# Attention scores in pairs of PSUM banks, exponentials of 1024, and maxima in two pairs around them

## The chip, the cores and the metric

The kernel runs on one core of one Trainium2 chip. The metric is the device time of one execution in microseconds (us), lower is better. TensorE is called PE here, VectorE DVE, ScalarE ACT, GpSimd POOL and SyncE SP, as in the profile.

## What is computed

Two layers, each of an attention and a feedforward part with adaptive normalisation. The change touches only the attention of layer 1, which the reference writes so (x is the residual stream, 4 batches of 2048 tokens with 256 channels; 16 heads of 16 channels):

```python
    def _L1_attn_ref(x, Wq, Wk, Wv, Wp, bp):
        B, G, C = x.shape
        H = NUM_HEADS
        hd = C // H
        scale = hd ** (-0.5)
        ...
        attn = jnp.einsum('bhqd,bhkd->bhqk', q, k) * scale
        attn = jax.nn.softmax(attn, axis=-1)
        o = jnp.einsum('bhqk,bhkd->bhqd', attn, v)
        o = o.transpose(0, 2, 1, 3).reshape(B, G, C)
        out = jnp.einsum('bgc,oc->bgo', o, Wp) + bp
        return out
```

## The kernel before

The program is a row of stages: modulation, attention and feedforward of layer 0, the projections of layer 1 (`project1`), then `attention1` and `feedforward1`. In `attention1` queries and keys come from DRAM as three bf16 parts each, so that a few bf16 matmuls make an fp32 product.

There are 64 heads (4 batches of 16, `HEADS`), and each runs through 16 tiles of 128 keys: a **slot** is one such tile with all 2048 queries of the head, 1024 slots in all (`SLOTS`). The softmax needs each query's greatest score ahead of its exponentials. So every score is computed twice:

- The **maxima**: 64 pieces a head, each one matmul of 128 queries by 512 keys (L1363, 48 rows of the array) into a bank of PSUM, and a reduction on DVE (L1254). After a head's 64th piece DVE reduces them to `top` (L1257), POOL splits that in two parts (`split_top`), PE turns it (L1401, the **turn**), ACT copies it to `topT` (L1337), and SP stores it by four DMAs as two more rows of the queries' operand `qb` (`load_top`).
- The **scores**: for each slot four groups of 512 queries (q = 0 to 3), each the sum of two matmuls, of 48 rows (L1389, "A") and of 50 rows with the maxima in it (L1395, "B"). ACT takes the exponential out of PSUM into `prob` (L1341), and `weigh` multiplies with the values and a column of ones (L1412, four matmuls, each shown as two instructions) and sums in one bank over the head's 16 slots. ACT copies the sums out at the head's end (`copy_out`, L1330).

The maxima run ahead of the scores: 92 pieces (`PROLOGUE`) come first, then four a slot, so that slots 0 to 1000 have four each and the last 23 have none. From the second batch on, 8 slots in a row of its second head also have a **product** (L1372, L1373: the output projection of the batch before, for 256 tokens), which DVE adds to x (L1261) and takes statistics of (L201, one or two a slot).

PSUM has 8 banks. Before: banks 0 to 3 are a ring for "units" (scores and turns, in the order of the list `UNITS`), bank 4 holds the sums of `weigh`, banks 5 to 7 are a ring of three for "steps" (maxima and products, numbered by `NUMBER`). Each engine's order is written out in Python and is fixed. A step waits until the step three before it has been read:

```python
                bank = ps[:, W_BANK + c % W_BANKS, :]
                if c >= W_BANKS:
                    step_read.ready(pe, c - W_BANKS)
```

A unit waits likewise for the unit four before it (`free_bank`). Two matmuls whose operands lie in rows 0 to 49 and in rows 64 to 113 (`half` 0 and 64) use different rows of the array and can run side by side. PE's order in slot g is: A, A, B, B for q = 0 and 1 of slot g + 1; A for q = 2, the first maximum, B, the second maximum; `weigh(g)`; a turn if there is one (once a head, at slot 11 of 16); A for q = 3, the third maximum, B, the fourth maximum; a product if there is one.

Of the kernel before, what the change touches and what calls it, by code (L numbers as in the profile page):

```python
# [1054 lines left out]
def attention1(core, qk_parts, v_rows):  # L1055
# [13 lines left out]
    S_BANKS, O_BANK, W_BANK, W_BANKS = 4, 4, 5, 3  # L1069
# [4 lines left out]
    def plan():  # L1074

        wide, turns, stats = ([[] for _ in range(SLOTS)] for _ in range(3))
        for k in range(PROLOGUE, HEADS * PIECES):
            wide[(k - PROLOGUE) // GB].append(("max", k // PIECES, k % PIECES))  # L1080
            if k % PIECES == PIECES - 1:
                turns[(k - PROLOGUE) // GB + TOP_AFTER].append(k // PIECES)
        for b in range(B - 1):
            for j in range(PRODUCTS):
                at = (b + 1) * H * TB + PRODUCT_AT + PRODUCT_EVERY * j
                wide[at].append(("product", b, j))
                for i in range(2):
                    stats[at + STATS_AFTER + i].append(b * TB + j * 2 + i)
        first = [("max", k // PIECES, k % PIECES) for k in range(PROLOGUE)]
        last = [("product", B - 1, j) for j in range(PRODUCTS)]  # L1090
        return first, wide, turns, stats, last

    FIRST, WIDE, TURNS, STATS, LAST_STEPS = plan()
    NUMBER = {step: i for i, step in enumerate(FIRST + sum(WIDE, []) + LAST_STEPS)}
    UNITS = [("turn", 0, 0)] + [("score", 0, q) for q in range(GB)]
    for g in range(SLOTS):
        ahead = [("score", g + 1, q) for q in range(GB) if g + 1 < SLOTS]
        UNITS += ahead[0:3] + [("turn", n, 0) for n in TURNS[g]] + ahead[3:4]
    UNIT = {unit: u for u, unit in enumerate(UNITS)}

    with ExitStack() as ctx:
# [22 lines left out]
        bp_all, bp_hi, bp_rest = sb("bp_all", [3, B, D]), sb("bp_hi", [3, B, D], BF16), sb("bp_rest", [3, B, D])  # L1124
# [7 lines left out]
        step_filled, step_read, top_ready, top_paired, units_in, units_out, pv_summed, o_copied, den_inverted, o_normed = (  # L1132
            tiles(n) for n in ("step_filled", "step_read", "top_ready", "top_paired", "units_in", "units_out", "pv_summed",
                               "o_copied", "den_inverted", "o_normed"))
# [6 lines left out]
        def _(sp):  # L1141
# [11 lines left out]
            def load_a(n):  # L1153
                r, done = n % A_RING, a_loaded[n % A_RING]
                if n >= A_RING:
                    units_in.ready(sp, UNIT["score", (n - A_RING) * TB + TB - 1, GB - 1])
# [7 lines left out]
            def load_b(n):  # L1164
                r, done = n % B_RING, b_loaded[n % B_RING]
                if n >= B_RING:
                    units_in.ready(sp, UNIT["score", (n - B_RING) * TB + TB - 1, GB - 1])
# [6 lines left out]
            def load_top(n):  # L1174
                units_out.ready(sp, UNIT["turn", n, 0])
                if n >= B_RING:
                    units_in.ready(sp, UNIT["score", (n - B_RING) * TB + TB - 1, GB - 1])
# [62 lines left out]
        def _(dve):  # L1240
# [8 lines left out]
            def step(kind, n, index):  # L1249
                c = NUMBER[kind, n, index]  # L1250
                bank = ps[:, W_BANK + c % W_BANKS, :]
                step_filled.ready(dve, c)
                if kind == "max":
                    step_read.done(dve.tensor_reduce(pieces[:, n % 2, index // GB, index % GB:index % GB + 1], bank, AX_X, ALU.max))  # L1254
                    if index == PIECES - 1:
                        step_read.ready(dve, c)
# [16 lines left out]
            for g in range(SLOTS):  # L1273
# [4 lines left out]
                for tile in STATS[g]:  # L1278
                    step_read.ready(dve, NUMBER["product", tile // TB, (tile % TB) // 2])
# [4 lines left out]
            for tile in range(T - TB, T):  # L1284
                step_read.ready(dve, NUMBER["product", tile // TB, (tile % TB) // 2])
# [4 lines left out]
        def _(pool):  # L1290
# [8 lines left out]
            def split_top(n):  # L1299
                top_ready.ready(pool, n)  # L1300
                if n >= 1:
                    units_in.ready(pool, UNIT["turn", n - 1, 0])
# [19 lines left out]
        def _(act):  # L1322
            for s in (units_out, o_copied):
# [20 lines left out]
            copy_out(HEADS - 1)  # L1344
# [3 lines left out]
        def _(pe):  # L1348
            for s in (step_filled, units_in, pv_summed):
# [26 lines left out]
            def free_bank(u):  # L1376
                if u >= S_BANKS:
                    units_out.ready(pe, u - S_BANKS)

            def score(g, q, part, half):  # L1380


                n, t, u = g // TB, g % TB, UNIT["score", g, q]
                to = ps[:, u % S_BANKS, :]
                keys, tokens = slice(t * P, (t + 1) * P), slice(q * GN, (q + 1) * GN)
                if part == 0:
                    free_bank(u)
                    rows, r = slice(half, half + A_ROWS), n % A_RING
                    pe.matmul(to, ka[rows, r, keys], qa[rows, r, tokens], start=True, stop=False)  # L1389
                else:  # L1390
                    rows, r = slice(half, half + B_ROWS), n % B_RING
                    if t == 0 and q == 0:
                        pe.wait_ge(b_loaded[r], (n // B_RING + 1) * B_LOAD)
                        pe.wait_ge(top_in, (n + 1) * TOP_LOAD)
                    units_in.done(pe.matmul(to, kb[rows, r, keys], qb[rows, r, tokens], start=False, stop=True))  # L1395

            def turn(n):
                u = UNIT["turn", n, 0]
                top_paired.ready(pe, n)
                free_bank(u)  # L1400
                units_in.done(pe.transpose(ps[0:2 * TB, u % S_BANKS, 0:P], top_pair[:, :, :].rearrange("p a t -> p (a t)"),  # L1401
                                           core.ident[:, :]))

            def weigh(g):
                n, t = g // TB, g % TB
                units_out.ready(pe, UNIT["score", g, GB - 1])
# [11 lines left out]
            turn(0)  # L1418
            for q in range(0, GB, 2):
                for part in range(2):  # L1420
                    score(0, q, part, 0)
                    score(0, q + 1, part, 64)
            for g in range(SLOTS):
                beside = [one for one in WIDE[g] if one[0] == "max"]
                if g + 1 < SLOTS:
                    for part in range(2):
                        score(g + 1, 0, part, 0)
                        score(g + 1, 1, part, 64)
                for part in range(2):
                    if g + 1 < SLOTS:  # L1430
                        score(g + 1, 2, part, 0)
                    for one in beside[part:part + 1]:
                        step(*one, half=64)
                weigh(g)
                for n in TURNS[g]:
                    turn(n)
                for part in range(2):
# [408 lines left out]
```

## Time and profile before

| | us |
|---|---|
| runs: median (lowest to highest) of 3 | 4358.36 (4357.23 to 4363.04) |
| the profiled execution, its own time | 4364.2 |
| its span in the profile | 4362.4 |
| busy in the span: PE, DVE, ACT, POOL | 3985.4, 3836.2, 2851.4, 548.6 |
| busy on L1254 (reductions), L1341 (exponentials) | 2542.9, 2117.3 |
| busy on L1363, L1389, L1395, L1412 (PE) | 1344.0, 1170.3, 1163.2, 1093.3 |

All sums below are made against the profiled execution, which took 5.8 us more than the median. The busy time of PE is the time in which at least one matmul was under way; instructions overlap there, and also on DVE and ACT, where the next starts before the one before has ended. So a stage is read by the distance between starts, not by busy shares.

### The profile page before, as it was taken

What the parts mean: (1) busy time and instruction counts of PE and PEld (TensorE: products, weight loads), DVE (VectorE), ACT (ScalarE), POOL (GpSimd) and SP (SyncE); (2) the same over time, 40 slices, a digit from 0 to 9 for tenths busy, and PEclk for the clock granted to TensorE, in tenths of its full rate; (3) what the DMA queues carried; (4) which work ended last, traced back from release to release, by engine and by line L of the source; (5) the groups of instructions that cost most, each with busy time, mean ns of one, the idle gap of its engine ahead of it and who ended that gap; (6) DMA issues with size and microseconds to landing.
All of it is one profiled execution on the core that took longest, in us unless ns stands there. A gap on an engine that the chain in (4) does not pass through costs nothing. (4 is left out here: it accounts for less than half of the span.)

```text
span 4362.4 us, 73343 instructions
## 1 busy us (share of the span) xinstructions
PE 3985.4 (91%) x25404; PEld 1560.5 (36%) x25404; DVE 3836.2 (88%) x6655; ACT 2851.4 (65%) x5590; POOL 548.6 (13%) x627
## 2 busy tenths in 40 slices
PE   7777567979999999999999999999999996799998
PEld 4544224622222223222223322222322222455555
DVE  6766785679999998999999999999899992899998
ACT  4443565718888886888887788888688883333333
POOL 1222333400000000000000000000000000333332
PEclk9888667969999999999999999999999998899999
DMA  3000002521221221122222121221122121000000
GB/s 118 1 0 0 0 0 88 189 80 40 63 55 51 63 55 51 47 60 58 53 59 56 47 56 53 61 57 52 45 61 58 52 53 33 8 14 15 13 14 16
DMA packets 268536, 206.85 MB, mean 47 GB/s; under 512 B 177195, under 2 KB 229169, under 8 KB 267188
## 3 DMA queue, kind: packets, MB, share of 16 engines
q1 hardware_dynamic: 268212, 202.71, 16.7%
q8 instruction: 181, 2.97, 0.3%
q14 instruction: 143, 1.17, 0.1%
HBM read 142.32 MB, written 59.24 MB: 46 GB/s over the span
## 5 line engine op out<-in xcount | busy, mean ns | idle before, releaser
L1254 DVE TENSOR_REDUCE a_pieces<-ps 128x1 f32<-128x512 f32 x4096 | 2542.9, 683 | 58.8 <-PE ps L1363 50.1
L1341 ACT ACTIVATE a_prob<-ps 128x512 f32<-128x512 f32 x4096 | 2117.3, 604 | 471.6 <-PE ps L1395 471.4
L1363 PE MATMUL ps<-a_ka,a_qa 48*128 48x512 bf16 x4096 | 1344.0, 387 | 22.7 <-DMA a_ka<-qk_parts 21.7
L1389 PE MATMUL ps<-a_qa,a_ka 48*128 48x512 bf16 x4096 | 1170.3, 380 | 14.1 <-ACT a_prob L1341 14.1
L1395 PE MATMUL ps<-a_qb,a_kb 50*128 50x512 bf16 x4096 | 1163.2, 378 | 3.5 <-DMA a_qb<-a_topT 3.5
L1412 PE MATMUL ps<-a_prob,a_vh 128*32 128x512 f32 x8192 | 1093.3, 606 | 0.7 <-ACT a_prob L1341 0.7
L1389 PEld LDWEIGHTS ps<-a_qa,a_ka 48*128 48x128 bf16 x4096 | 291.2, 94 | 987.1 <-ACT a_prob L1341 849.2
L1363 PEld LDWEIGHTS ps<-a_ka,a_qa 48*128 48x128 bf16 x4096 | 310.1, 94 | 366.7 <-DVE a_pieces L1254 240.0
L1395 PEld LDWEIGHTS ps<-a_qb,a_kb 50*128 50x128 bf16 x4096 | 292.4, 95 | 240.8 <-issue 5.1
L1759 PE MATMUL ps<-f_w_gu,f_xT 128*128 128x512 f32 (+1 forms) x768 | 334.9, 573 | 32.4 <-ACT f_xT L1586 32.4
L1303 POOL CAST a_top_hi<-a_top 128x16 bf16<-128x16 f32 x64 | 12.6, 197 | 2322.0 <-DVE a_top L1257 2322.0
L1412 PEld LDWEIGHTS ps<-a_prob,a_vh 128*32 128x32 f32 x8192 | 161.2, 108 | 255.0 <-ACT a_prob L1341 229.6
L1605 ACT ACTIVATE f_hT<-ps 128x512 f32<-128x512 f32 x64 | 38.2, 597 | 287.1 <-PE ps L1770 287.1
L1781 PE MATMUL ps<-f_w_gated,f_hT 128*128 (+3 forms) x768 | 193.4, 394 | 2.1 <-ACT f_hT L1608 2.0
L1759 PEld LDWEIGHTS ps<-f_w_gu,f_xT 128*128 128x128 f32 x768 | 137.7, 192 | 160.6 <-issue 95.9
L1781 PEld LDWEIGHTS ps<-f_w_gated,f_hT 128*128 128x128 f32 (+1 forms) x768 | 136.6, 190 | 62.7 <-issue 24.9
L1708 POOL TENSOR_TENSOR f_hq<-f_ht,f_scale 128x704 f32<-128x704 f32 x64 | 88.7, 1386 | 395.6 <-DVE f_ht L1465 390.7
L782 DVE SCALAR_TENSOR_TENSOR f_gT<-f_relu,f_w,f_gT 128x512 f32<-128x512 f32 x112 | 109.8, 981 | 11.7
L941 DVE TENSOR_TENSOR p_rest<-ps,p_parts 128x512 f32<-128x512 f32 x64 | 42.7, 684 | 85.0 <-ACT p_parts L998 85.0
L1039 PE MATMUL ps<-p_hT,p_w_qk 128*128 128x512 f32 x256 | 113.2, 595 | 0.0
L733 PE MATMUL ps<-a_mix,a_qT 128*128 128x136 f32 x256 | 68.6, 368 | 45.0 <-DVE a_qT L548 36.5
L871 PE MATMUL ps<-f_w_gated,f_gT 128*128 (+1 forms) x128 | 62.2, 580 | 48.7 <-DVE x L789 44.9
(210 smaller groups left out, 3673.5 us busy)
## 6 DMA issues: line engine op xcount, KB each, us to landing
qk_parts<-p_parts SPq DMA_DIRECT2D x64, 384.0 KB, 2.9
a_qb<-qk_parts SPq DMA_DIRECT2D x128, 192.0 KB
a_kb<-qk_parts SPq DMA_DIRECT2D x384, 64.0 KB
a_qa<-qk_parts SPq DMA_DIRECT2D x128, 128.0 KB
a_ka<-qk_parts SPq DMA_DIRECT2D x128, 128.0 KB
o_rows<-a_o_raw SPq DMA_DIRECT2D x64, 256.0 KB, 13.4
x<-in_L_attn_x SPq DMA_DIRECT2D x4, 2048.0 KB, 15.0
v_rows<-p_v SPq DMA_DIRECT2D x16, 512.0 KB, 3.8
```

What stands on the lines that cost most here:

```text
L733: pe.matmul(out_ps[j % 2][:, c, :], qT[:, p, c, j * P:(j + 1) * P], mix[:, c, :], start=True, stop=True)
L782: relu_used.done(dve.scalar_tensor_tensor(gT[:, q % 2, :], relu[:, j, :], w2[:, j:j + 1], gT[:, q % 2, :], ALU.mult, ALU.add))
L1039: ins = pe.matmul(ps[:, 2 + i, :], w_qk[:, c, i * P:(i + 1) * P], hT[:, q % 2, c, :], start=(c == 0), stop=(c == C - 1))
L1254: step_read.done(dve.tensor_reduce(pieces[:, n % 2, index // GB, index % GB:index % GB + 1], bank, AX_X, ALU.max))
L1341: units_out.done(act.activation(prob[:, g % 2, q, :], ps[:, u % S_BANKS, :], ACT.Exp, scale=0.25))
L1363: ins = pe.matmul(bank, qa[rows, r, t * P:(t + 1) * P], ka[rows, r, key:key + GN], start=True, stop=True)
L1389: pe.matmul(to, ka[rows, r, keys], qa[rows, r, tokens], start=True, stop=False)
L1395: units_in.done(pe.matmul(to, kb[rows, r, keys], qb[rows, r, tokens], start=False, stop=True))
L1412: ins = pe.matmul(ps[32 * q:32 * q + 32, O_BANK, :], vh[:, n % 2, t, :], prob[:, t % 2, q, :], start=(t == 0), stop=(t == TB - 1))
L1708: h_quant.done(pool.tensor_tensor(blocks(hq[:, p, :]), blocks(ht[:, p, :]), by_block(scale[:, p, :]), ALU.mult))
L1759: ins = pe.matmul(gu_ps[p][:, a:e], xT[:, p, c, :], w_gu[:, c, a:e], start=(c == 0), stop=(c == C - 1))
L1781: ins = pe.matmul(ps[:, 7, D:2 * D], hT[0:k, p, c, :], w_gated[0:k, b, c, :], start=(c == 0), stop=(c == FC - 1))
```

## The change

It does five things in `attention1`; the other stages are untouched.

1. The scores use banks 0 and 1 as one pair and 2 and 3 as another. `score(g, pair)` issues A, A, B, B for two groups of 512 queries, and one exponential of 128x1024 reads both banks. The pair waits for the same pair's exponential of the slot before.
2. The maxima stand in two pairs: the first two behind the first pair of scores, the other two behind the second. Each pair uses both halves of the rows.
3. `weigh(g)` comes behind all of these.
4. The turn is now a step: it takes a bank of the ring of three, stands behind `weigh`, and its reader is ACT. Since two engines read steps, `READ` numbers the steps for each, and DVE passes over turns.
5. `copy_out` stands ahead of the slot's exponentials. `bp_all` and `bp_rest` are now views of `over`.

```diff
-        wide, turns, stats = ([[] for _ in range(SLOTS)] for _ in range(3))
+        wide, stats = ([[] for _ in range(SLOTS)] for _ in range(2))
+        turns = []
...
-                turns[(k - PROLOGUE) // GB + TOP_AFTER].append(k // PIECES)
+                turns.append(((k - PROLOGUE) // GB + TOP_AFTER, k // PIECES))
...
+        for g, n in turns:
+            wide[g].append(("turn", n, 0))
+        first = [("max", k // PIECES, k % PIECES) for k in range(PROLOGUE)] + [("turn", 0, 0)]
...
-            for u, (kind, g, q) in enumerate(UNITS):
-                units_in.ready(act, u)
                 if kind == "turn":
-                    if g >= 2:
-                        act.wait_ge(top_in, (g - 1) * TOP_LOAD)
-                    units_out.done(act.activation(topT[:, g % 2, :], ps[0:2 * TB, u % S_BANKS, 0:P], ACT.Copy))
-                    continue
-                if q == 0 and g >= 2:
-                    pv_summed.ready(act, g - 2)
-                units_out.done(act.activation(prob[:, g % 2, q, :], ps[:, u % S_BANKS, :], ACT.Exp, scale=0.25))
-                if g % TB == 0 and q == 1 and g >= TB:
+                    if n >= 2:
+                        act.wait_ge(top_in, (n - 1) * TOP_LOAD)
+                    step_out.done(act.activation(topT[:, n % 2, :], ps[0:2 * TB, W_BANK + c % W_BANKS, 0:P], ACT.Copy))
+
+            def weights(g):
+                for pair in range(2):
+                    if g >= 2 and pair == 0:
+                        pv_summed.ready(act, g - 2)
+                    pairs_in.ready(act, 2 * g + pair)
+                    pairs_out.done(act.activation(prob[:, g % 2, 2 * pair:2 * pair + 2, :], ps[:, 2 * pair:2 * pair + 2, :],
+                                                  ACT.Exp, scale=0.25))
+
+            for one in FIRST:
+                step(*one)
+            weights(0)
+            for g in range(SLOTS):
+                if g % TB == 0 and g >= TB:
                     copy_out(g // TB - 1)
+                if g + 1 < SLOTS:
+                    weights(g + 1)
+                for one in WIDE[g]:
+                    step(*one)
...
                 if c >= W_BANKS:
-                    step_read.ready(pe, c - W_BANKS)
-                if kind == "max":
+                    before = STEPS[c - W_BANKS]
+                    if reader(before) == "act":
+                        step_out.ready(pe, READ[before])
+                    else:
+                        step_read.ready(pe, READ[before])
+                if kind == "turn":
+                    top_paired.ready(pe, n)
+                    ins = pe.transpose(bank[0:2 * TB, 0:P], top_pair[:, :, :].rearrange("p a t -> p (a t)"), core.ident[:, :])
+                elif kind == "max":
...
+            def score(g, pair):
+
+
+                n, t = g // TB, g % TB
+                keys = slice(t * P, (t + 1) * P)
+                if g >= 1:
+                    pairs_out.ready(pe, 2 * (g - 1) + pair)
+                for j in range(2):
+                    q, rows, r = 2 * pair + j, slice(64 * j, 64 * j + A_ROWS), n % A_RING
+                    pe.matmul(ps[:, q, :], ka[rows, r, keys], qa[rows, r, q * GN:(q + 1) * GN], start=True, stop=False)
...
+                for j in range(2):
+                    q, rows, r = 2 * pair + j, slice(64 * j, 64 * j + B_ROWS), n % B_RING
+                    ins = pe.matmul(ps[:, q, :], kb[rows, r, keys], qb[rows, r, q * GN:(q + 1) * GN], start=False, stop=True)
+                pairs_in.done(ins)
...
                 beside = [one for one in WIDE[g] if one[0] == "max"]
-                if g + 1 < SLOTS:
-                    for part in range(2):
-                        score(g + 1, 0, part, 0)
-                        score(g + 1, 1, part, 64)
-                for part in range(2):
+                for pair in range(2):
                     if g + 1 < SLOTS:
-                        score(g + 1, 2, part, 0)
-                    for one in beside[part:part + 1]:
-                        step(*one, half=64)
+                        score(g + 1, pair)
+                    for j, one in enumerate(beside[2 * pair:2 * pair + 2]):
+                        step(*one, half=64 * j)
                 weigh(g)
-                for n in TURNS[g]:
-                    turn(n)
-                for part in range(2):
-                    if g + 1 < SLOTS:
-                        score(g + 1, 3, part, 0)
-                    for one in beside[2 + part:3 + part]:
-                        step(*one, half=64)
```

Two places show the order of the instructions. The first is PE in a plain slot. Before (L1363 is a maximum, L1389 and L1395 are A and B, L1412 is `weigh`; the rows run from one `weigh` to the next):

```order
L1412 MATMUL ps<-a_prob,a_vh 32x512 x4
L1389 MATMUL ps<-a_qa,a_ka 128x512
L1363 MATMUL ps<-a_ka,a_qa 128x512
L1395 MATMUL ps<-a_qb,a_kb 128x512
L1363 MATMUL ps<-a_ka,a_qa 128x512
L1389 MATMUL ps<-a_qa,a_ka 128x512 x2
L1395 MATMUL ps<-a_qb,a_kb 128x512 x2
L1389 MATMUL ps<-a_qa,a_ka 128x512
L1363 MATMUL ps<-a_ka,a_qa 128x512
L1395 MATMUL ps<-a_qb,a_kb 128x512
L1363 MATMUL ps<-a_ka,a_qa 128x512
L1412 MATMUL ps<-a_prob,a_vh 32x512 x4
```

Now, in the changed kernel, from one `weigh` (L1437) to the next, with the maxima as L1398 and A and B as L1420 and L1426:

```order
L1437 MATMUL ps<-a_prob,a_vh 32x512 x4
L1420 MATMUL ps<-a_qa,a_ka 128x512 x2
L1426 MATMUL ps<-a_qb,a_kb 128x512 x2
L1398 MATMUL ps<-a_ka,a_qa 128x512 x2
L1420 MATMUL ps<-a_qa,a_ka 128x512 x2
L1426 MATMUL ps<-a_qb,a_kb 128x512 x2
L1398 MATMUL ps<-a_ka,a_qa 128x512 x2
L1437 MATMUL ps<-a_prob,a_vh 32x512 x4
```

Behind `weigh` there stood an A and a maximum; now there stand four score matmuls ahead of the first maximum, and all four maxima of a slot lie between two `weigh`s in the order 1, 2, 3, 4, where they lay as 3, 4, 1, 2.

The second place is ACT at the end of a head. Before (L1337 is the turn's copy, L1341 the exponentials, L1330 the copy of the sums):

```order
L1337 ACTIVATE a_topT<-ps 32x128
L1341 ACTIVATE a_prob<-ps 128x512 x15
L1330 ACTIVATE a_o_raw<-ps 128x512
L1341 ACTIVATE a_prob<-ps 128x512 x49
L1337 ACTIVATE a_topT<-ps 32x128
```

Now (L1352, L1359 and L1342 in their places):

```order
L1352 ACTIVATE a_topT<-ps 32x128
L1359 ACTIVATE a_prob<-ps 128x1024 x8
L1342 ACTIVATE a_o_raw<-ps 128x512
L1359 ACTIVATE a_prob<-ps 128x1024 x24
L1352 ACTIVATE a_topT<-ps 32x128
```

A head has 32 exponentials in place of 64, and the copy of the sums has moved from between the second and the third exponential of the next head's first slot to a place behind all of that slot's.

## Rows read from the trace of the kernel before

**Rows 1.** Windows: stretch, length, busy us of each engine, TensorE clock, DMA

```profile
909.00:970.00 61.00, 56.85 (x104) 9.73 (x102) 60.30 (x101) 2.88 (x5) 0.61 (x3) 0.50 0.20 51
...
1490.00:1750.00 260.00, 256.80 (x1954) 81.76 (x1950) 242.87 (x409) 198.32 (x387) 7.96 (x19) 1.00 0.20 53
```

**Rows 2.** Timeline of one slot: start us, us, engine, line, what, idle before

```profile
2004.99 0.39 PE L1363 MATMUL ps<-a_ka,a_qa 48*128 48x512 bf16 x1
...
2005.43 0.38 PE L1389 MATMUL ps<-a_qa,a_ka 48*128 48x512 bf16 x2
...
2005.63 2.06 ACT L1341 ACTIVATE a_prob<-ps 128x512 f32<-128x512 f32 x4 [0.43 <-PE ps L1395]
2005.65 0.38 PE L1395 MATMUL ps<-a_qb,a_kb 50*128 50x512 bf16 x2
...
2006.17 0.39 PE L1363 MATMUL ps<-a_ka,a_qa 48*128 48x512 bf16 x1
...
2006.48 1.06 PE L1412 MATMUL ps<-a_prob,a_vh 128*32 128x512 f32 x8
...
2007.48 0.39 PE L1363 MATMUL ps<-a_ka,a_qa 48*128 48x512 bf16 x1
```

**Rows 3.** Timeline of DVE within that slot

```profile
2005.42 0.69 DVE L1254 TENSOR_REDUCE a_pieces<-ps 128x1 f32<-128x512 f32 x1
```

**Rows 4.** Who waited for L1254: us in total, times

```profile
  PEld ps L1363: 240.0, 1010
```

**Rows 5.** Timeline of a product slot, PE, ACT and DVE

```profile
1722.34 1.13 PE L1372 MATMUL ps<-a_w_gated,a_oT 128*128 128x256 f32 x4
...
1724.88 0.39 PE L1389 MATMUL ps<-a_qa,a_ka 48*128 48x512 bf16 x2
...
1725.52 0.60 ACT L1341 ACTIVATE a_prob<-ps 128x512 f32<-128x512 f32 x1 [2.68 <-PE ps L1395]
...
1725.55 0.37 PE L1363 MATMUL ps<-a_ka,a_qa 48*128 48x512 bf16 x1
...
1725.85 0.64 PE L1412 MATMUL ps<-a_prob,a_vh 128*32 128x512 f32 x4
...
1726.25 2.47 DVE L1254 TENSOR_REDUCE a_pieces<-ps 128x1 f32<-128x512 f32 x4
...
1727.08 0.38 PE L1363 MATMUL ps<-a_ka,a_qa 48*128 48x512 bf16 x1
...
1727.58 1.13 PE L1372 MATMUL ps<-a_w_gated,a_oT 128*128 128x256 f32 x4
```

**Rows 6.** Timeline of DVE in the prologue: 64 pieces of head 0

```profile
909.42 38.36 DVE L1254 TENSOR_REDUCE a_pieces<-ps 128x1 f32<-128x512 f32 x64 [7.08 <-PE ps L1363]
```

**Rows 7.** Line L1014 of `project1`: ns min/median/max, first and last start

```profile
L1014 ACT ACTIVATE p_v<-ps x16: 1023/1026/1030, 720.1 to 887.2; 128x1024 f32<-128x1024 f32 x16
```

**Rows 8.** Timeline of PE at a turn

```profile
2002.28 0.28 PE L1401 MATMUL ps<-ident,a_top_pair 128*32 128x128 f32 x1
2002.49 0.09 PEld L1389 LDWEIGHTS ps<-a_qa,a_ka 48*128 48x128 bf16 x1
```

**Rows 9.** Groups of lines, ACT, from 973 to 1362 us

```profile
L1341 ACT ACTIVATE a_prob<-ps 128x512 f32<-128x512 f32 x613 | 316.5, 604 | 62.3 <-PE ps L1395 62.3
```

**Rows 10.** Timeline of ACT at the end of a head

```profile
1254.93 0.60 ACT L1330 ACTIVATE a_o_raw<-ps 128x512 f32<-128x512 f32 x1 [0.42 <-PE ps L1412]
```

**Rows 11.** Who waited for POOL's L1305: us in total, times

```profile
  PE ps L1401: 9.6, 7
```

**Rows 12.** Timeline of PE in the tail, slots without maxima

```profile
3616.35 1.07 PE L1412 MATMUL ps<-a_prob,a_vh 128*32 128x512 f32 x8
...
3618.76 1.06 PE L1412 MATMUL ps<-a_prob,a_vh 128*32 128x512 f32 x8
```

**Rows 13.** Timeline of PE in the first slot, at the lower clock

```profile
971.63 1.79 PE L1412 MATMUL ps<-a_prob,a_vh 128*32 128x512 f32 x8
973.35 0.39 PE L1389 MATMUL ps<-a_qa,a_ka 48*128 48x512 bf16 x1
```

More of the change, by code:

```diff
@@ L1088, in plan, with reader @@
                     stats[at + STATS_AFTER + i].append(b * TB + j * 2 + i)
-        first = [("max", k // PIECES, k % PIECES) for k in range(PROLOGUE)]
+        for g, n in turns:
+            wide[g].append(("turn", n, 0))
+        first = [("max", k // PIECES, k % PIECES) for k in range(PROLOGUE)] + [("turn", 0, 0)]
         last = [("product", B - 1, j) for j in range(PRODUCTS)]
[L1091 to L1099, printed above, removed]
+        return first, wide, stats, last
+    FIRST, WIDE, STATS, LAST_STEPS = plan()
+    def reader(step):
+        return "act" if step[0] == "turn" else "dve"
+    STEPS = FIRST + sum(WIDE, []) + LAST_STEPS
+    NUMBER = {step: i for i, step in enumerate(STEPS)}
+    READ = {}
+    for by in ("dve", "act"):
+        READ.update({one: i for i, one in enumerate(one for one in STEPS if reader(one) == by)})
     with ExitStack() as ctx:
@@ L1155, in load_a @@
                 if n >= A_RING:
-                    units_in.ready(sp, UNIT["score", (n - A_RING) * TB + TB - 1, GB - 1])
+                    pairs_in.ready(sp, 2 * ((n - A_RING) * TB + TB - 1) + 1)
                 q, k = part(0, n), part(1, n)
@@ L1166, in load_b @@
                 if n >= B_RING:
-                    units_in.ready(sp, UNIT["score", (n - B_RING) * TB + TB - 1, GB - 1])
+                    pairs_in.ready(sp, 2 * ((n - B_RING) * TB + TB - 1) + 1)
                 q, k = part(0, n), part(1, n)
@@ L1174, in load_top @@
             def load_top(n):
-                units_out.ready(sp, UNIT["turn", n, 0])
+                step_out.ready(sp, READ["turn", n, 0])
                 if n >= B_RING:
-                    units_in.ready(sp, UNIT["score", (n - B_RING) * TB + TB - 1, GB - 1])
+                    pairs_in.ready(sp, 2 * ((n - B_RING) * TB + TB - 1) + 1)
                 for at in (0, 64):
@@ L1249, in step @@
             def step(kind, n, index):
+                if reader((kind, n, index)) == "act":
+                    return
                 c = NUMBER[kind, n, index]
@@ L1278, in _ @@
                 for tile in STATS[g]:
-                    step_read.ready(dve, NUMBER["product", tile // TB, (tile % TB) // 2])
+                    step_read.ready(dve, READ["product", tile // TB, (tile % TB) // 2])
                     tile_stats(order, core, [tile])
@@ L1284, in _ @@
             for tile in range(T - TB, T):
-                step_read.ready(dve, NUMBER["product", tile // TB, (tile % TB) // 2])
+                step_read.ready(dve, READ["product", tile // TB, (tile % TB) // 2])
                 tile_stats(order, core, [tile])
@@ L1301, in split_top @@
                 if n >= 1:
-                    units_in.ready(pool, UNIT["turn", n - 1, 0])
+                    step_filled.ready(pool, NUMBER["turn", n - 1, 0])
                 order(pool.tensor_copy(top_hi[:, :], top[:, :]))
@@ L1322, in _ @@
         def _(act):
[L1323 removed]
+            for s in (step_out, pairs_out, o_copied):
                 s.start(act)
@@ L1374, in step @@
                 step_filled.done(ins)
[L1376 to L1395, printed above, removed]
@@ L1404, in weigh @@
             def weigh(g):
                 n, t = g // TB, g % TB
-                units_out.ready(pe, UNIT["score", g, GB - 1])
+                pairs_out.ready(pe, 2 * g + 1)
                 if t == 0:
```

37 lines of the change are left out of this document (19 added, 18 removed).

## The prediction

> **What bounds the kernel now.** I read the page first, to see that the attention of layer 1 is by far the longest stage and that neither TensorE (PE), VectorE (DVE) nor ScalarE (ACT) is idle much in it; then the table of windows, which shows that the stage runs at the full TensorE clock of 2.4 GHz (granted 1.00, against 0.50 in the prologue of maxima before it) [rows 1]; then the timeline of one slot, since the stage is 1024 slots of one 128-key tile each, and 1001 of them carry four maxima. In the rows of the old kernel, A is the first scores' matmul (L1389), B the second (L1395), "maximum" the matmul L1363 with the reduction L1254 that reads it, and "values" the eight instructions of L1412.
>
> The reader is to see a loop of 2.49 us that closes through VectorE. The slot's third maximum starts on PE at 2004.99 [rows 2]; its reduction starts 0.43 later and takes 0.69 [rows 3]; 0.06 after its end the next slot's second maximum starts, at 2006.17, because it is three steps later in a ring of three banks. The weight load before it waits for DVE, once in nearly every slot: 1010 times [rows 4]. The values follow 0.31 later, at 2006.48, and 1.00 after that the third maximum of the next slot starts, at 2007.48 [rows 2]. So 1.18 + 0.31 + 1.00 = 2.49. The profile puts the wait ahead of the values down to ACT, but in a product slot, where ACT had stood idle for 2.68 and had nothing to deliver, the same step from maximum to values took 0.30 [rows 5]; ACT is therefore not in the loop, or only level with it.
>
> Two floors lie under the loop. DVE alone reads 64 pieces in 38.36 us, 0.60 a piece [rows 6]: 2.39 a slot. PE issues a pair on the two halves of its rows every 0.22 (2005.43 to 2005.65) [rows 2]; six such steps, 0.09 more before the values (0.31 less 0.22) and the values' 1.00 make 2.41.
>
> **The change, part by part.** The slot now reads A A, B B (first pair of banks), maxima 1 and 2, A A, B B (second pair), maxima 3 and 4, values.
>
> *The fourth maximum.* Three banks still hold four maxima, so the fourth waits for the reduction of the first of its own slot. From a maximum's matmul to the matmul three steps later costs the 1.18 above when DVE is free, and here it is: the slot before gave it its last piece long ago (below). Before, the waiting stretch began straight behind the values. Now A A, B B stand between the values and the first maximum: 2 x 0.22 = 0.44 more inside the loop. The score steps of the second pair (0.44) and maximum 3 run inside the 1.18 and cost nothing. New slot: 0.44 + 1.18 + 0.31 + 1.00 = 2.93, against 2.49: +0.44. With t = 0 at the first A, maximum 1 starts at 0.44, its reduction runs 0.87 to 1.56, maximum 4 starts at 1.62, the values at 1.93. DVE reads the four at a pace of 0.60 from 0.87, the last from 2.67 to 3.36, and the next slot's first is ready at 3.80. DVE has 0.44 idle, so nothing hides there. 1001 x 0.44 = **+440 us**.
>
> *Exponentials of 1024.* The trace has none. Nearest is a copy of 1024 from PSUM, 1.03 [rows 7]; the ends are two exponentials end to end, 2 x 0.60 = 1.21, and the same at the present pace of 0.49 ((2.06 - 0.60) / 3), 0.97 [rows 2]. I take 1.03. The first pair is full at 0.64, so ACT works from 0.64 to 1.67 and then to about 2.6, or to 3.1 at the dear end; PE wants that second pair's banks at 2.93 + 0.66 = 3.59. Cost nothing at either end: the cover is the wait for maximum 4. If that wait were gone, PE's turn would be 2.41 and even 1.21 a pair would then about fill ACT.
>
> *The turn* takes 0.21 of PE once a head now (2002.28 to 2002.49) [rows 8]. It does so behind the values too, in a step bank. Its bank is that of maximum 2, read by 2.15; ACT reads it in its idle time, SP's load of it follows as before, POOL's next split waits for the same instruction. Change 0.
>
> *Head ends.* In 389 us the stage ran 613 / 4 = 153.25 slots, 2.54 each [rows 9]: 0.045 over a plain slot, 0.7 a head, of which 0.21 is the turn. The rest is the copy of the sums, which waits 0.42 for the values and then pushes the exponentials [rows 10], and the reduction to the top on a full DVE. Now ACT has over 1 us free, copies at 0.1 to 0.7 of a slot and is needed at 1.93; DVE's 0.44 takes the top. 0.47 x 63 heads = **-29**. Seven turns waited for POOL, 9.6 us in all [rows 11]; the eleven slots ahead of a turn grow by 4.8 us, so these waits of 1.4 go: **-10**.
>
> *Product slots* (24). One lasts 5.24 now (1722.34 to 1727.58), closed through DVE: the product takes 2.54 of PE, and behind the product's addition and two statistics the first maximum read starts 1.37 after the slot's first A (1724.88 to 1726.25) [rows 5]. New: 1.37 + 0.69 + 0.06 = 2.12 to maximum 4, + 0.31 + 1.00 + 2.54 = 5.97. The first three of a batch come earlier in the statistics (5.48, 5.48, 5.65), and two slots behind it carry 0.65 more. That is 23.6 over plain slots a batch, against 8 x 2.75 = 22: 3 x 1.6 = **+5**.
>
> *Tail.* 23 slots without maxima take 2.41 (3616.35 to 3618.76) [rows 12]. In pairs PE needs 4 x 0.22 + 0.09 + 1.00 = 1.97, and the exponentials' chain makes it about 2.1: **-7**. First slot and the small buffers laid into another: under 1.
>
> The sum is 440 - 29 - 10 + 5 - 7 = +399. The profiled execution took 4364.2 (its span 4362.4), giving 4763; the median of the runs shown is 4358.4, 5.8 lower, giving **4758**.
>
> *The clock.* PE will stand idle 0.30 in each slot (1.32 to 1.62), where it has one gap of under 0.1 now. In the trace PE kept 1.00 through product slots that have a gap of 0.28 (1727.08 + 0.22 to 1727.58) [rows 1, 5], and stood at 0.50 in the prologue, where it waited for DVE at each piece. I take no change of clock. The Trainium skill (TensorE: Matmul & The Clock Gate, "A second HAM failure mode: psum-queue depth-cycling") says that a kernel which pauses shortly between groups of matmuls as it cycles PSUM banks can swing between the two clocks. By it the sum would not be +399 but a good deal more; it is the second rival below.
>
> **The rivals.** *Faster: the ring does not bind.* If maximum 4 found its bank free when PE reaches it at 1.10, the slot would be PE's 2.41, level with DVE's 2.39: 1001 x -0.08 = -80, with -29, -10, -7 and about -7 in the product slots: 4225. For it speak both floors, and that the pairs use both halves of the rows throughout. The point from which it decides is the time from the first maximum's matmul to the free bank: under 0.66, where the rows show 1.18. Only a wait aimed at another step could do that, and the code's is on the step three before. Chance 0.04; a result between, near no change, 0.02.
>
> *Slower still: the clock falls.* At 1.2 GHz the values take 1.72 (971.63 to 973.35) [rows 13]; if the other steps of PE double, A A, B B take 0.88, the step to the values 0.6, and maximum to maximum about 1.4. That is 4.6 a slot, +1.67. A tenth of the slots gives +167, 4925; all of them, over 6400. Against it speaks the product slot's gap at full clock. By the skill's rule named above this would happen; the trace so far does not agree. Chance 0.05.
>
> *A wait in ACT's place.* If an exponential of 1024 took over 1.47, ACT's two would be longer than 2.93 and set the slot: at 1.6 it would be 3.2, +0.27 a slot, 5030. No row is near that [rows 2, 7]. Chance 0.02.
>
> **How the numbers follow.** The forecast has 0.87. Its own error is some 0.03 a slot in the three steps of the loop, 30 us, and 15 in the small terms; a reduction that starts later beside a full second pair, or a slightly longer step to the values, adds to the upper end. Range 4690 to 4830. Over 0.2% (9 us) is what a measurement of this kernel can tell from no change. Faster 0.04, within 0.2% 0.02, slower 0.94.
>
> **What would show it.** Right: first values to next values 2.93 in plain slots; the weight load of the fourth maximum waiting 0.3 for DVE about 1000 times, hence some 300 us of wait on that line; DVE idle 0.4 a slot ahead of the first reduction; exponentials of 1.03, ACT's share falling; the granted clock still 0.99 or 1.00; product slots near 6.0; tail slots near 2.1; no turn waiting for POOL. Wrong: values 2.4 apart with DVE full, which would be the faster rival; matmuls of 0.6 in the stage, the clock; a wait of the second A A pair for ACT, the exponentials.

## The result and the profile after

The changed kernel takes 4739.85 us (median of 4 runs, 4736.52 to 4740.44) where the kernel before takes 4357.8 us beside it: a ratio of 1.0883, with a 95% interval of 1.0866 to 1.0900. It is slower by 382 us; the forecast was 4758, or +399.

The profiled execution has a span of 4734.7 us, 372.3 more than that of before. The first rows say where the difference lies. They are those of the exponentials' line, in this kernel and in the one before: minimum, median and maximum of one in ns, then the first and the last start.

```profile
L1359 ACT ACTIVATE a_prob<-ps x2048: 1018/1023/1058, 958.3 to 4018.6; 128x1024 f32<-128x1024 f32 x187
```

```profile
L1341 ACT ACTIVATE a_prob<-ps x4096: 592/605/658, 968.7 to 3644.5; 128x512 f32<-128x512 f32 x196
```

From first to last exponential it is now 3060.3 us (4018.6 less 958.3) and was 2675.8: +384.5, all of the change in the medians. The stages ahead, whose code is the same, happened to end 10 us earlier in this execution; that is why the spans differ by less than the medians.

The window of the middle of that stage, to be set beside the second of [rows 1] (columns as there):

```profile
1490.00:1750.00 260.00, 248.19 (x1784) 67.36 (x1777) 221.76 (x366) 175.50 (x189) 3.66 (x18) 1.00 0.18 48
```

The clock is 1.00 as before. PE, DVE and ACT are each less busy than there: none became the bound by its own work. So the time is in a wait, and the timeline of one slot of the changed kernel shows which (start, us, engine, line; L1420 is A, L1426 is B, L1398 the maximum's matmul, L1437 the values):

```profile
2456.68 0.39 PE L1420 MATMUL ps<-a_qa,a_ka 48*128 48x512 bf16 x2
...
2456.91 0.38 PE L1426 MATMUL ps<-a_qb,a_kb 50*128 50x512 bf16 x2
...
2457.13 0.38 PE L1398 MATMUL ps<-a_ka,a_qa 48*128 48x512 bf16 x2
...
2457.39 1.94 ACT L1359 ACTIVATE a_prob<-ps 128x1024 f32<-128x1024 f32 x2 [0.99 <-PE ps L1426]
2457.54 2.48 DVE L1266 TENSOR_REDUCE a_pieces<-ps 128x1 f32<-128x512 f32 x4 [0.44 <-PE ps L1398]
...
2457.78 0.90 PE L1398 MATMUL ps<-a_ka,a_qa 48*128 48x512 bf16 x2
2458.29 0.09 PEld L1398 LDWEIGHTS ps<-a_ka,a_qa 48*128 48x128 bf16 x1 [0.63 <-DVE a_pieces L1266]
2458.61 0.16 PEld L1437 LDWEIGHTS ps<-a_prob,a_vh 128*32 128x32 f32 x8 [0.23 <-ACT a_prob L1359]
2458.61 1.06 PE L1437 MATMUL ps<-a_prob,a_vh 128*32 128x512 f32 x8
2459.60 0.10 PEld L1420 LDWEIGHTS ps<-a_qa,a_ka 48*128 48x128 bf16 x2 [0.84 <-ACT a_prob L1359]
```

The same slot's first reduction alone, from a narrower window of DVE:

```profile
2457.54 0.69 DVE L1266 TENSOR_REDUCE a_pieces<-ps 128x1 f32<-128x512 f32 x1 [0.44 <-PE ps L1398]
```

Read it as a loop. The first A at 2456.68; maximum 1 at 2457.13, 0.45 later; its reduction from 2457.54 to 2458.23; 0.06 after that the weight load of maximum 4 at 2458.29, which is 1.16 after maximum 1; the values 0.32 after it at 2458.61; 0.99 to the next A at 2459.60. The slot lasts 2.92 where it lasted 2.49 [rows 2]. PE stands idle from about 2458.00 (maximum 3, 2457.78, and one step of 0.22) to 2458.29. DVE is idle for 0.44 and ACT for 0.99 in each slot.

Two traps lie in these rows. The weight load's "0.63 <-DVE" is not the time that PE's matmuls lost: it counts from the end of the weight load before, which had been fetched early. The matmuls lost 0.29. And the weight loads of the values and of the first A name ACT, though what they need from ACT was long done. The values at 2458.61 read the exponentials of the slot before, the last of which ended at 2456.40 (0.99 ahead of 2457.39). The A at 2459.60 needs the banks that this slot's first exponential reads, and that one, of 1.02, ended at 2458.41.

The waits of the whole run (who waited, for whom, us in total, times, longest) show that it is so in nearly every one of the 1001 slots (the 1090 waits of the second row are those and some 90 of the prologue):

```profile
ACT a_prob L1359 <- PE ps L1426: 963.4, 955, 4.0
...
PEld ps L1398 <- DVE a_pieces L1266: 684.4, 1090, 1.3
DVE a_pieces L1266 <- PE ps L1398: 422.1, 972, 6.7
```

The second of them answers to [rows 4], 240.0 before. In a product slot PE (L1407 is the product) shows the same wait, with 5.96 from values to values, where two products of [rows 5] stood 5.24 apart:

```profile
1823.80 1.06 PE L1437 MATMUL ps<-a_prob,a_vh 128*32 128x512 f32 x8
...
1827.34 0.39 PE L1420 MATMUL ps<-a_qa,a_ka 48*128 48x512 bf16 x2
...
1829.44 0.39 PE L1398 MATMUL ps<-a_ka,a_qa 48*128 48x512 bf16 x1 [0.63 <-DVE a_pieces L1266]
1829.76 0.64 PE L1437 MATMUL ps<-a_prob,a_vh 128*32 128x512 f32 x4
```

The values in the tail, which answer to [rows 12], are 2.19 and 2.09 apart, and 2.10 on the mean of its slots:

```profile
3983.94 1.07 PE L1437 MATMUL ps<-a_prob,a_vh 128*32 128x512 f32 x8
3986.13 1.07 PE L1437 MATMUL ps<-a_prob,a_vh 128*32 128x512 f32 x8
3988.22 1.07 PE L1437 MATMUL ps<-a_prob,a_vh 128*32 128x512 f32 x8
```

### The profile page after: what moved, and what is told of

It reads as the page before. It is cut to its first block and busy times, and to the rows that moved or that the text cites. A ratio compares the mean times of both kernels' runs of the same rounds, so it can differ in the third digit from the quotient of the medians.

```text
span 4734.7 us, 71297 instructions
## 1 busy us (share of the span) xinstructions
PE 4238.8 (90%) x25404; PEld 1555.9 (33%) x25404; DVE 3844.7 (81%) x6655; ACT 2724.0 (58%) x3542; POOL 548.8 (12%) x627
## 5 line engine op out<-in xcount | busy, mean ns | idle before, releaser
L1359 ACT ACTIVATE a_prob<-ps 128x1024 f32<-128x1024 f32 x2048 | 1984.9, 1021 | 964.0 <-PE ps L1426 963.4
L1398 PE MATMUL ps<-a_ka,a_qa 48*128 48x512 bf16 x4096 | 1198.8, 385 | 165.7 <-DMA a_ka<-qk_parts 21.3
L1437 PE MATMUL ps<-a_prob,a_vh 128*32 128x512 f32 x8192 | 1092.1, 605 | 0.7 <-ACT a_prob L1359 0.7
L1420 PE MATMUL ps<-a_qa,a_ka 48*128 48x512 bf16 x4096 | 786.6, 381 | 1.4 <-ACT a_prob L1359 0.3
L1426 PE MATMUL ps<-a_qb,a_kb 50*128 50x512 bf16 x4096 | 780.7, 378 | 3.5 <-DMA a_qb<-a_topT 3.5
L1398 PEld LDWEIGHTS ps<-a_ka,a_qa 48*128 48x128 bf16 x4096 | 297.8, 95 | 944.4 <-DVE a_pieces L1266 684.4
L1420 PEld LDWEIGHTS ps<-a_qa,a_ka 48*128 48x128 bf16 x4096 | 198.2, 93 | 925.3 <-ACT a_prob L1359 794.1
L1426 PEld LDWEIGHTS ps<-a_qb,a_kb 50*128 50x128 bf16 x4096 | 199.4, 94 | 125.7 <-issue 4.8
L1437 PEld LDWEIGHTS ps<-a_prob,a_vh 128*32 128x32 f32 x8192 | 161.6, 108 | 237.6 <-ACT a_prob L1359 220.3
```

The lines of the kernel that those rows point to most:

```text
L1359: pairs_out.done(act.activation(prob[:, g % 2, 2 * pair:2 * pair + 2, :], ps[:, 2 * pair:2 * pair + 2, :], ACT.Exp, scale=0.25))
L1398: ins = pe.matmul(bank, qa[rows, r, t * P:(t + 1) * P], ka[rows, r, key:key + GN], start=True, stop=True)
L1420: pe.matmul(ps[:, q, :], ka[rows, r, keys], qa[rows, r, q * GN:(q + 1) * GN], start=True, stop=False)
L1426: ins = pe.matmul(ps[:, q, :], kb[rows, r, keys], qb[rows, r, q * GN:(q + 1) * GN], start=False, stop=True)
L1437: ins = pe.matmul(ps[32 * q:32 * q + 32, O_BANK, :], vh[:, n % 2, t, :], prob[:, t % 2, q, :], start=(t == 0), stop=(t == TB - 1))
```

## The experiments

My theory in one sentence: with three banks for four maxima a slot lasts the time of the ring (from one maximum's matmul to the one three steps later, 1.16 to 1.18) plus the longest stretch on PE between two maxima that follow each other. Before, the longest stretch was maximum 2, values, maximum 3: 0.31 + 1.00. Now it is maximum 4, values, A, A, B, B, maximum 1: 0.44 more. The rivals blame the place of the values, the wide exponentials, or the pairs.

Slot lengths below are the medians of the distances between the starts of the values over all slots of the trace. Ratios are to the kernel before, run beside each set: 4359.58 for the first four experiments.

### The values between the pairs of maxima (e1_values_mid)

```diff
                 for pair in range(2):
                     if g + 1 < SLOTS:
                         score(g + 1, pair)
                     for j, one in enumerate(beside[2 * pair:2 * pair + 2]):
                         step(*one, half=64 * j)
-                weigh(g)
+                    if pair == 0:
+                        weigh(g)
```

> The changed kernel with one edit: the values' product stands between the first pair of maxima and the second pair of scores, no longer last. My theory (the ring of three banks: a slot lasts 1.18 us from a maximum to the one three steps later, plus the longest stretch on PE between two maxima that follow each other) expects no gain: the longest stretch is still 0.31 + 1.00 + 0.44 = 1.75, now between maxima 2 and 3, so slots of 2.92 and a total of 4740 within 15 us; the wait for DVE moves from the fourth maximum to the second. The rival, that putting the values last is what costs (they leave the exponentials or PE with nothing beside them), expects slots near 2.5 and a total near 4320.

Measured: 4787.68 (ratio 1.0977, 1.0959 to 1.0995), slots of 2.92. PE in one slot:

```profile
2483.10 1.06 PE L1437 MATMUL ps<-a_prob,a_vh 128*32 128x512 f32 x8
2484.10 0.39 PE L1420 MATMUL ps<-a_qa,a_ka 48*128 48x512 bf16 x2
2484.33 0.38 PE L1426 MATMUL ps<-a_qb,a_kb 50*128 50x512 bf16 x2
2484.55 0.38 PE L1398 MATMUL ps<-a_ka,a_qa 48*128 48x512 bf16 x2
2484.76 0.38 PE L1420 MATMUL ps<-a_qa,a_ka 48*128 48x512 bf16 x2
2484.98 0.38 PE L1426 MATMUL ps<-a_qb,a_kb 50*128 50x512 bf16 x2
2485.20 0.90 PE L1398 MATMUL ps<-a_ka,a_qa 48*128 48x512 bf16 x2
2486.02 0.64 PE L1437 MATMUL ps<-a_prob,a_vh 128*32 128x512 f32 x4
```

The values have moved by half a slot and the plain slot is the same to 0.01: the rule holds, and the place of the values by itself costs nothing. The pair that waits (0.90 for two) is now the one ahead of them, maxima 1 and 2. My total of 4740 was 48 us too low, 33 outside the 15 that I gave it. By the starts of the values, the slot of a turn lasts 3.52 and the one at a head's end 3.30, where the changed kernel has 3.14 and 2.92, and the tail's slots 2.75 in place of 2.10: about 46 and 14 us, of which the product slots (5.24, not 5.96) give back some 16. I had not worked these out. In the slot of a turn the trace has the turn behind maxima 3 and 4; it takes a bank of the ring as well, so that maximum 2 waits for the reduction of maximum 4 and no longer for that of maximum 3, which ends 0.60 earlier. In the first slot of a head the values (at 2775.53 in one of them) wait for ACT's copy of the sums, which ends at 2775.38, since ACT had an exponential of that slot to do ahead of it.

### Exponentials of 512 in the changed kernel (e2_exp_512)

```diff
-                    pairs_out.done(act.activation(prob[:, g % 2, 2 * pair:2 * pair + 2, :], ps[:, 2 * pair:2 * pair + 2, :],
-                                                  ACT.Exp, scale=0.25))
+                    act.activation(prob[:, g % 2, 2 * pair, :], ps[:, 2 * pair, :], ACT.Exp, scale=0.25)
+                    pairs_out.done(act.activation(prob[:, g % 2, 2 * pair + 1, :], ps[:, 2 * pair + 1, :], ACT.Exp, scale=0.25))
```

> The changed kernel with one edit: each exponential of 1024 is again two of 512; order and pairs stay. My theory (ScalarE has over 1 us free in each slot) expects slots of 2.92 and the same total, 4740 within 10 us. The rival, that the wide exponentials hold the banks of the scores too long, expects a gain: up to 0.4 us a slot, a total down to some 4330.

Measured: 4742.89 (1.0873, 1.0854 to 1.0891), slots of 2.92. The wide exponentials neither cost nor give anything here; only the tail tells them apart (2.17 a slot against 2.10).

### A reduction of half the bank (e3_half_read)

```diff
-                    step_read.done(dve.tensor_reduce(pieces[...], bank, AX_X, ALU.max))
+                    step_read.done(dve.tensor_reduce(pieces[...], bank[:, 0:GN // 2], AX_X, ALU.max))
```

> The changed kernel with one edit: the reduction of a maximum reads 256 of the 512 columns of its bank, so that half of the keys are left out of the maxima; all else, PE's work too, stays. My theory has the duration of that reduction once in every slot's loop, so the slot gets shorter one for one by what the reduction does: between 0.20 and 0.30 us (half of the pace of 0.60 at most), slots of 2.62 to 2.72, a total of 4440 to 4540. The rivals (PE's own work or the exponentials set the slot) expect no change, 4740 within 10 us.

Measured: 4451.2 (1.0216, 1.0199 to 1.0233), slots of 2.655. One reduction of this kernel, first of its slot:

```profile
2304.53 0.42 DVE L1266 TENSOR_REDUCE a_pieces<-ps 128x1 f32<-128x256 f32 x1 [1.24 <-PE ps L1398]
```

It is shorter by 0.27 (0.69 to 0.42), and the slot is shorter by 0.27 (2.923 to 2.655), though DVE waited for PE 1.24 ahead of it. An engine that is idle for nearly half of the time (busy 140 of 260 us) takes part in setting the pace, by the duration of one instruction and not by its share. 268 of the 289 us are slots; the other 20 are mostly the prologue of 92 maxima, which waits for DVE at every piece and which I had left out of the expectation.

### The old kernel with one more step in its longest stretch (e6_old_gap)

```diff
-                for part in range(2):
-                    if g + 1 < SLOTS:
-                        score(g + 1, 3, part, 0)
-                    for one in beside[2 + part:3 + part]:
-                        step(*one, half=64)
+                if g + 1 < SLOTS:
+                    score(g + 1, 3, 0, 0)
+                    score(g + 1, 3, 1, 0)
+                for one in beside[2:4]:
+                    step(*one, half=64)
```

> The kernel before with one edit: behind the values' product the fourth group's two score matmuls stand ahead of the third and fourth maxima, where they alternated with them. Nothing else changes: exponentials of 512, four score banks, the values in their old place, the turn among the scores. My theory: the stretch between maxima 2 and 3 grows by one matmul step, from 1.31 to 1.53, so slots of 2.71 in place of 2.49 and a total of 4358 + 1001 x 0.22 = 4575 within 20 us. The rivals, that pairs, wide exponentials or the place of the values cost the time, expect no change here: 4358 within 10 us.

Measured: 4553.86 (1.0445, 1.0427 to 1.0462), slots of 2.738 in place of 2.496. PE from values to values:

```profile
2362.22 1.06 PE L1412 MATMUL ps<-a_prob,a_vh 128*32 128x512 f32 x8
2363.22 0.39 PE L1389 MATMUL ps<-a_qa,a_ka 48*128 48x512 bf16 x1
2363.22 0.39 PE L1363 MATMUL ps<-a_ka,a_qa 48*128 48x512 bf16 x1
2363.44 0.38 PE L1395 MATMUL ps<-a_qb,a_kb 50*128 50x512 bf16 x1
2363.45 0.38 PE L1363 MATMUL ps<-a_ka,a_qa 48*128 48x512 bf16 x1
...
2364.64 0.39 PE L1363 MATMUL ps<-a_ka,a_qa 48*128 48x512 bf16 x1
2364.96 0.64 PE L1412 MATMUL ps<-a_prob,a_vh 128*32 128x512 f32 x4
```

DVE's first reduction behind the values:

```profile
2363.89 0.69 DVE L1254 TENSOR_REDUCE a_pieces<-ps 128x1 f32<-128x512 f32 x1 [0.26 <-PE ps L1363]
```

From the values 1.00 to A (2363.22), 0.22 to B (2363.44), 0.45 to the reduction, 0.69 and 0.06 to the second maximum (2364.64), 0.32 to the next values (2364.96): 2.74. The order of the rows holds a surprise: maximum 3 stands behind B in the program, yet its matmul is recorded beside A, at 2363.22. Its reduction did not follow 0.43 later, as elsewhere, but only when B too was done. So the loop has the length that the program's order gives it. Neither pairs nor wide exponentials nor a moved product are in this kernel, and over half of the loss a slot is (0.24 of 0.43).

The total is 21 us under my 4575, 1 us outside its range. From first values to last the trace is 201 us longer than before the change: 242 in plain slots, less 35 at heads' ends and in waits for POOL and less 8 in product slots, which I had left at nothing. So most of what the change gains at the heads' ends comes with any longer slot, in the old order too.

### The fourth maximum behind the values (e4_fourth_behind)

```diff
-                    for j, one in enumerate(beside[2 * pair:2 * pair + 2]):
-                        step(*one, half=64 * j)
+                    for one in beside[2 * pair:2 * pair + 1]:
+                        step(*one, half=0)
+                    if pair == 0:
+                        for one in beside[1:2]:
+                            step(*one, half=64)
                 weigh(g)
+                for one in beside[3:4]:
+                    step(*one, half=64)
```

The run also writes `score` out in two functions, one for A and one for B, which are called in the same order; that part of the edit is left out here.

> The changed kernel with one edit: the third maximum stays ahead of the values' product and the fourth stands behind it, on the other half of the rows than the scores that follow, so that all of a slot's matmuls still run two by two. My theory: the longest stretch between two maxima is again 0.31 + 1.00 = 1.31, the slot 1.18 + 1.31 = 2.49, as before the change, while the small gains of the change at the heads' ends, in the waits for POOL and in the tail stay: 4740 - 1001 x 0.43 = 4310, some 1% under the kernel before (4358), range 4290 to 4330. The rival, that the wide exponentials or the score pairs cost time of their own, expects 4358 or more.

Measured: 4331.14 against 4352.83 beside it (0.9951, 0.9937 to 0.9965), slots of 2.488. In a second set of runs it took 4332.86 against 4356.77 (0.9944, 0.9930 to 0.9957), as the expectation of that set said:

> The kernel with the fourth maximum behind the values, unchanged, on the same chip as the run with the turn moved, so that the two can be set side by side: 4331 within 8 us, slots of 2.49.

PE in one slot (L1416 and L1424 are A and B, L1398 the maxima, L1441 the values):

```profile
2251.48 1.06 PE L1441 MATMUL ps<-a_prob,a_vh 128*32 128x512 f32 x8
2252.48 0.39 PE L1398 MATMUL ps<-a_ka,a_qa 48*128 48x512 bf16 x1
2252.49 0.60 PE L1416 MATMUL ps<-a_qa,a_ka 48*128 48x512 bf16 x2
...
2253.65 0.39 PE L1398 MATMUL ps<-a_ka,a_qa 48*128 48x512 bf16 x1
2253.97 0.64 PE L1441 MATMUL ps<-a_prob,a_vh 128*32 128x512 f32 x4
```

From maximum 4 at 2252.48 to maximum 3 of the next slot at 2253.65 it is 1.17, to the values 0.32, and 1.00 to the next maximum 4. One maximum in another place takes away the whole loss, with the pairs and the wide exponentials kept. The total lies 21 us above my 4310, 1 us outside the range: the slot of a turn lasts 2.94, which I had taken for 2.70, and the slot with the reduction to the top, on a DVE that is full again, is longer by 0.16 once a head. Together that is 25 us over 63 heads. The slot of a turn (the turn itself is at 1825.84):

```profile
1825.53 0.39 PE L1398 MATMUL ps<-a_ka,a_qa 48*128 48x512 bf16 x1
...
1826.70 0.09 PEld L1398 LDWEIGHTS ps<-a_ka,a_qa 48*128 48x128 bf16 x1 [0.31 <-DVE a_pieces L1266]
...
1827.16 0.38 PE L1398 MATMUL ps<-a_ka,a_qa 48*128 48x512 bf16 x1
```

Here the turn is one of the three steps behind maximum 4 (1825.53), so it is maximum 2 and not maximum 3 that waits 1.17 for it (1826.70). Behind that PE still has 0.46 to maximum 3 and 0.30 to the values: 1.00 + 1.17 + 0.46 + 0.30 = 2.93.

### The same with exponentials of 512 (e5_fourth_512)

The edit is that of e2_exp_512, made in the kernel with the fourth maximum behind the values.

> The kernel of the run before (fourth maximum behind the values) with each exponential of 1024 as two of 512. My theory: nothing in the plain slots, since four exponentials take 1.95 of 2.49 us; at the heads' ends 1.95 and the copy's 0.49 still fit, so the same total within 8 us; the tail may lose 3 to 5 us. If the wide exponential is what gives the gain over the kernel before, this falls back to some 4350.

Measured: 4330.79 (0.9949, 0.9934 to 0.9964), slots of 2.487. The tail lost 1.5 us, less than the 3 to 5 expected. The wide exponential is worth nothing that can be measured in a kernel that is ahead of the old one either.

### The turn ahead of the fourth maximum (e7_turn_ahead)

```diff
-            wide[g].append(("turn", n, 0))
+            wide[g].insert(3, ("turn", n, 0))
...
                 weigh(g)
+                for one in WIDE[g]:
+                    if one[0] == "turn":
+                        step(*one)
                 for one in beside[3:4]:
                     step(*one, half=64)
                 for one in WIDE[g]:
-                    if one[0] != "max":
+                    if one[0] == "product":
                         step(*one)
```

> The kernel with the fourth maximum behind the values, and one more edit: the turn stands between the values and the fourth maximum, no longer behind that maximum. In the run before, the slot of a turn lasted 2.94 us, 0.45 over the plain 2.49, since a step of the turn between the fourth maximum and the next slot's maxima made the waits of two rings follow each other in one slot. My theory: now the only stretch that grows is the one between maxima 3 and 4, by the turn's 0.21, so 2.70 in that slot: 63 x 0.23 = 15 us less, 4315 where the run before had 4331. If the turn's cost has another cause (its reader ScalarE, or POOL), nothing changes.

Measured: 4316.68 against 4356.77 (0.9902, 0.9887 to 0.9917), the fastest of the kernels that compute everything, 1% under the kernel before and 16 us under the kernel without this edit in the same set. Its turn slot (L1392 is the turn):

```profile
1828.71 1.06 PE L1441 MATMUL ps<-a_prob,a_vh 128*32 128x512 f32 x8
1829.71 0.28 PE L1392 MATMUL ps<-ident,a_top_pair 128*32 128x128 f32 x1
1829.92 0.39 PE L1398 MATMUL ps<-a_ka,a_qa 48*128 48x512 bf16 x1
...
1831.10 0.39 PE L1398 MATMUL ps<-a_ka,a_qa 48*128 48x512 bf16 x1
1831.41 0.64 PE L1441 MATMUL ps<-a_prob,a_vh 128*32 128x512 f32 x4
```

It lasts 2.70: 1.00 + 0.21 + 1.18 + 0.31. Size and place are as expected; the cause that I gave for the 0.45 was not quite it. One ring is at work and not two: what the turn's place decides is which maximum waits for the fourth, and how much PE has left to do behind that wait.

### A reduction of half the bank in the old kernel (e9_old_half_read)

The edit is that of e3_half_read, made in the kernel before (L1254).

> The kernel before with one edit: the reduction of a maximum reads 256 of 512 columns, so half of the keys are left out of the maxima. The same edit took 0.27 us from each slot of the changed kernel. Here my theory has 1.18 - 0.27 + 1.31 = 2.22 for the loop through VectorE, less than the 2.41 that PE's own matmuls need, so PE takes over: slots of 2.41, a gain of 0.08 x 1001 and up to 0.5 a head, 4250 within 20 us. That is the pace that the faster rival of the prediction gave the changed kernel. If the old loop ran through ScalarE, there would be no gain in the plain slots.

Measured: 4259.49 (0.9781, 0.9766 to 0.9796), slots of 2.407. From values to values PE stops nowhere: behind the values' 1.00 a step starts every 0.21 to 0.23, and the next values 0.31 behind the last step:

```profile
2199.81 1.06 PE L1412 MATMUL ps<-a_prob,a_vh 128*32 128x512 f32 x8
...
2201.91 0.37 PE L1363 MATMUL ps<-a_ka,a_qa 48*128 48x512 bf16 x1
2201.91 0.38 PE L1395 MATMUL ps<-a_qb,a_kb 50*128 50x512 bf16 x1
2202.22 0.64 PE L1412 MATMUL ps<-a_prob,a_vh 128*32 128x512 f32 x4
```

The same cut of 0.27 gave 0.27 in the changed kernel and only 0.09 here, where PE's floor of 2.41 ends it. This also confirms that the old loop ran through DVE, not through ACT.

## Why the prediction was right, point by point

- **The bound before.** The loop through DVE, and ACT outside it, as read. e9_old_half_read shows both; e6_old_gap lengthened the loop by moving nothing but matmuls.
- **The fourth maximum.** The mechanism and its place are as forecast: the wait, the 0.3 of idle PE, DVE's 0.44 of idle time. The size was 0.427 a slot, not 0.44. The added stretch is 0.45, but maximum 1 to 4 takes 1.16 where 1.18 was measured before. The one row that differs is the way from the matmul to its reduction, 0.41 (2457.13 to 2457.54) against 0.43 [rows 2, 3]. 1001 x 0.427 = 427 in place of 440: this 13 us is most of the miss of 17.
- **Exponentials.** 1.02 against 1.03 taken; no effect (e2_exp_512, e5_fourth_512).
- **Turn.** 3.14 in its slot, +0.22, and the same as before as said. In e4_fourth_behind the same turn cost 0.45, so "a turn costs its 0.21" holds only where it does not change which maximum the ring holds up.
- **Head ends and POOL.** What the slots outside the product slots take over plain ones fell from 54 to 13 us: 41 in all, against 39 forecast. Of the 54, 10 were waits for POOL, and no turn waits for POOL any more; 3 more were two short falls of the clock, below. That leaves 28 for the heads' ends, against 29.
- **Product slots.** 5.96 against 5.97 forecast, and 23.6 us over plain slots a batch, as forecast. Before it was 22.4 and not 22.0, since the slots behind a product are longer there too: +4, not +5. **Tail.** 2.10, as forecast, -7.
- **Clock.** The changed kernel keeps 1.00 from 990 to 4018 us. The idle 0.29 in each slot did not bring it down; the swing between the two clocks that the Trainium skill describes for a kernel that pauses between groups of matmuls (TensorE: Matmul & The Clock Gate, "A second HAM failure mode: psum-queue depth-cycling") does not show itself here.
- **A step that missed.** I said that the weight load of the fourth maximum would wait 0.3 and its line 300 us. It waited 0.63 and 684.4: I took the wait of the weight load for the idle time of the matmuls. The sum did not rest on it. The slower rival's 1.72 for the values at 1.2 GHz [rows 13] is also a little short, since the clock rose within them: a group wholly at 1.2 GHz takes 1.87 (e8_fourth_again, 971.02 to 972.88).

The two falls of the clock are in the trace of the kernel before, and I had overlooked them. Behind two of the seven turns that waited for POOL, PE ran at 1.2 GHz for a few us. One of them is a turn behind 1.55 us of idle PE; the window shortly behind it has the clock in its third column from the end, 0.50:

```profile
2370.67 0.28 PE L1401 MATMUL ps<-ident,a_top_pair 128*32 128x128 f32 x1 [1.55 <-POOL a_top_pair L1305]
```

```profile
2373.00:2376.00 3.00, 3.00 (x18) 0.73 (x12) 2.06 (x5) 1.19 (x3) 0.00 (x0) 0.50 0.03 4
```

Each of the two cost some 1.5 us beyond its wait. The change takes them away together with the waits for POOL.

From first values to last the two traces differ by 384 us: 427 in plain slots, + 4 in product slots, - 41 at heads' ends, turns and the clock, - 7 in the tail, + 1 in the first slot. The medians differ by 382.

## What to carry to other kernels

A ring with one buffer fewer than there are steps in a round of the loop (here three for four) holds the loop at the ring's own latency (fill, read, release) plus the longest stretch between two neighbouring steps, as long as that sum is above what each engine needs for its own work. Rings that are short by more than one buffer were not tried. So spread the steps around the longest instruction and put nothing else beside it; how busy the reader is says little about it. A step that comes once in a while, as the turn does, counts too, since it changes which step waits for which. Pairing instructions, or making a reader's instructions larger, gains nothing unless it shortens that sum: compute it for the new order, as one compares two schedules, before changing the code.

## What I had not expected of the hardware

- The weight load's wait in the profile can be over twice PE's loss (0.63 against 0.29), since the load ahead of it was fetched one step early.
- A reduction's duration falls with its columns, but by less than in proportion: 512 columns 0.69, 256 columns 0.42. The pace in the prologue falls by as much, from 0.60 to 0.34. The slot of the changed kernel follows the duration one for one.
- Two matmuls on different halves of the rows: in e6_old_gap the one that stands behind B in the program is recorded as starting a step ahead of B, while its reader is released only after B. Whether the start or the record of it is out of order, the runs do not settle.
- PE kept 2.4 GHz (granted clock 1.00 from 2000 to 2260 us) in every experiment, and the changed kernel did so with a tenth of each slot idle. The kernel before fell to 1.2 GHz for a few us behind two longer stops for POOL, one of them of 1.55 us.
